# The random-feature attention ahead of the layers: key shift, sums, gate and orders rewritten

## The edit

The step lists are now one per engine, and GpSimd has one too. What differs in the steps:

- Each half tile of key logits is shifted by its own token's and head's maximum as soon as that is found, by GpSimd (`k_shift`), and exponentiated by half (`k_exp`). The factor exp(own maximum - half the squared norm - the head's maximum) is computed on 64 columns and multiplied into the values (`weights`, tile `vw`).
- `k_sum` writes one bank, `pS`: for each tile eight pairs of heads, each with 32 stationary columns and its own 128 feature columns, four pairs in four column groups. The eps share of the denominator comes from a reduction and a per-row constant instead of a matmul; `k_turn` is two transposes.
- Logits of keys and queries share a ring of four banks; the other small results have a ring of three. `phi` has three buffers.
- The gate is multiplied into Wo (`wog`) and into the bias; the residual is added by a matmul with the identity into the same bank. Gates are computed on GpSimd.
- `h_turn` and `proj_k` go by halves; the squares of the keys and several evictions change engine; the loads are cut and ordered anew; memsets of the layers' buffers move to later places in GpSimd's list.

```diff
+FIRST = {
+    "tensor": [
+        ("mod", 0), ("h_turn", 0), ("h_turn", 1), ("rows", 0), ("proj_k", 0), ("proj_k", 1), ("proj_q", 0),
+        ("k_logits", 0), ("k_logits", 1), ("k_logits", 2), ("k_logits", 3), ("q_logits", 0),
+        ("k_logits", 4), ("k_logits", 5), ("q_logits", 1), ("k_logits", 6), ("k_logits", 7), ("key_norm", 0), ("proj_v", 0),
+        ("q_logits", 2), ("q_turn", 0), ("q_logits", 3), ("q_turn", 1), ("head_max", 0), ("q_logits", 4),
+        ("q_turn", 2), ("head_spread", 0), ("q_logits", 5), ("q_turn", 3), ("k_sum", 0), ("k_sum", 1), ("k_sum", 2),
+        ("q_turn", 4), ("k_sum", 3), ("q_turn", 5), ("k_turn", 0),
+        ("q_num", 0), ("q_num", 1), ("q_back", 0), ("q_back", 1), ("ctx_turn", 0), ("q_back", 2), ("ctx_turn", 1),
+        ("out", 0), ("ctx_turn", 2), ("out", 1), ("out", 2),
+    ],
+    "scalar": [
+        ("silu", 0), ("h_turn", 0), ("proj_k", 0), ("proj_k", 1), ("k_logits", 0), ("k_logits", 1), ("k_logits", 2),
+        ("k_logits", 3), ("k_exp", 0), ("q_exp", 0), ("k_logits", 4), ("k_exp", 1), ("k_logits", 5), ("k_exp", 2),
+        ("q_exp", 1), ("k_logits", 6), ("k_exp", 3), ("k_logits", 7), ("q_turn", 0), ("q_exp", 2), ("k_exp", 4),
+        ("head_max", 0), ("q_turn", 1), ("q_exp", 3), ("k_exp", 5), ("q_turn", 2), ("q_exp", 4), ("k_exp", 6), ("weights", 0), ("q_turn", 3),
+        ("k_exp", 7), ("q_exp", 5), ("q_turn", 4), ("q_turn", 5), ("k_turn", 0), ("q_num", 0), ("ctx_turn", 0),
+        ("ctx_turn", 1), ("out", 0), ("ctx_turn", 2), ("out", 1), ("out", 2), ("casts", 0),
+    ],
+    "vector": [
+        ("stats", 0), ("silu", 0), ("h_norm", 0), ("mod", 0), ("h_turn", 1), ("rows", 0), ("proj_q", 0),
+        ("k_max", 0), ("k_max", 1), ("k_max", 2), ("k_max", 3), ("q_logits", 0), ("k_max", 4),
+        ("k_max", 5), ("q_logits", 1), ("k_max", 6), ("k_max", 7), ("all_max", 0), ("q_logits", 2), ("proj_v", 0),
+        ("head_max", 0), ("q_logits", 3), ("head_spread", 0), ("q_logits", 4), ("q_logits", 5), ("k_sum", 0), ("k_turn", 0), ("q_num", 1), ("q_back", 0),
+        ("q_back", 1), ("q_back", 2), ("out", 0), ("out", 1), ("out", 2),
+    ],
+    "gpsimd": [
+        ("zeros", 0), ("h_root", 0), ("zeros", 1), ("proj_k", 0), ("k_shift", 0), ("k_shift", 1), ("k_shift", 2),
+        ("k_shift", 3), ("k_shift", 4), ("k_shift", 5), ("k_shift", 6), ("k_shift", 7),
+        ("weights", 0), ("weights", 1), ("weights", 2), ("weights", 3), ("gates", 0), ("zeros", 2),
+        ("tables", 0), ("out", 0), ("out", 1),
+    ],
+}
...
+        order = FIRST["tensor"]
+        lr = Ring(sem("lg1_full"), [sem(f"lg1_read{i}") for i in range(4)], [psum(f"pL{i}") for i in range(4)],
+                  ("k_logits", "q_logits"), order)
+        tr = Ring(sem("tr1_full"), [sem(f"tr1_read{i}") for i in range(3)], [psum(f"pU{i}") for i in range(3)],
...
+                   "head_spread", "k_turn", "q_num", "q_back", "ctx_turn", "out"), order)
+        pS = psum("pS")
...
             sp.dma_start(x0[:], a["x"]).then_inc(in_x, 16)
+            sp.dma_start(att[:, :A_K], a["att"][:, :A_K]).then_inc(in_a, 16)
             sp.dma_start(consts[:, :C_SHIFT], a["consts"][:, :C_SHIFT]).then_inc(in_id, 16)
-            sp.dma_start(att[:, :A_RF], a["att"][:, :A_RF]).then_inc(in_w, 16)
+            sp.dma_start(att[:, A_K:A_RF], a["att"][:, A_K:A_RF]).then_inc(in_w, 16)
             sp.dma_start(att[:, A_RF:], a["att"][:, A_RF:]).then_inc(in_rf, 16)
+            sp.dma_start(brow[:], a["brow"].partition_broadcast(P)).then_inc(in_b, 16)
             sp.dma_start(consts[:, C_SHIFT:], a["consts"][:, C_SHIFT:]).then_inc(in_c, 16)
-            sp.dma_start(brow[:], a["brow"].partition_broadcast(P)).then_inc(in_b, 16)
             load_qkv(sp, a, big, sems, 0)
...
+                elif kind == "zeros" and i == 1:
+
+                    pool.wait_ge(hn_ready, NT)
+                    nc.gpsimd.memset(big["pBD"][:], 0.0)
+                    nc.gpsimd.memset(big["kT"][:, :, 0:WIN], 0.0)
+                    nc.gpsimd.memset(big["vp"][:, 0], 0.0)
+                    nc.gpsimd.memset(big["xT"][:, :, 0:1], 0.0)
+                elif kind == "proj_k":
+                    for j in range(2):
+                        tr.emptied(pool, "proj_k", j)
+                    nc.gpsimd.tensor_tensor(ksq[:], kT[:], kT[:], ALU.mult).then_inc(ksq_ready, 1)
+                elif kind == "k_shift":
+                    t, c = divmod(i, 2)
+                    pool.wait_ge(k_max, i + 1)
+                    part = lg[:, t, c * HALF:(c + 1) * HALF].rearrange("p (h f) -> p h f", f=NF)
+                    nc.gpsimd.tensor_tensor(part, part, bcast(mk[:, t, c * 8:c * 8 + 8], NF), ALU.subtract)\
+                        .then_inc(k_shifted, 1)
+                elif kind == "weights":
+                    pool.wait_ge(w_ready, 1)
+                    tr.emptied(pool, "proj_v", 0)
+                    nc.gpsimd.tensor_tensor(
+                        vw[:, i, :, 0:2 * (DH1 + 1)].rearrange("p g (k c) -> p g k c", k=2),
+                        vext[:, i].rearrange("p g (k c) -> p g k c", k=2),
+                        comb[:, i].rearrange("p (g k) -> p g k", k=2).unsqueeze(3).broadcast_to([P, HP, 2, DH1 + 1]),
+                        ALU.mult).then_inc(vw_ready, 1)
...
+                    nc.gpsimd.tensor_tensor(wog[:], att[:, A_O:A_O + D], modr[:, 0], ALU.mult).then_inc(gates_ready, 1)
+                    nc.gpsimd.tensor_tensor(brow[:, 1], modr[:, 0], brow[:, 1], ALU.mult).then_inc(gate_steps, 1)
+                    pool.wait_ge(gate_steps, 7)
+                    nc.gpsimd.tensor_tensor(xga[:], x0[:, 0:OWN], over_heads(brow[:, 1], OWN), ALU.add)\
+                        .then_inc(gates_ready, 1)
+                elif kind == "zeros":
+                    nc.gpsimd.memset(big["qBD"][:], 0.0)
+                elif kind == "tables":
...
+                elif kind == "k_exp":
+                    t, c = divmod(i, 2)
+                    act.wait_ge(k_shifted, i + 1)
+                    part = lg[:, t, c * HALF:(c + 1) * HALF]
+                    nc.scalar.activation(part, part, ACT.Exp).then_inc(k_exped, 1)
...
+                elif kind == "out":
+
+                    act.wait_ge(stat2, 2 * i + 1)
+                    nc.scalar.activation(x1s[:, i], tr.bank(kind, i)[:, 0:D], ACT.Copy).then_inc(tr.read(kind, i), 1)
...
+                elif kind == "h_norm":
+                    dve.wait_ge(rs_ready, 1)
+                    for j in range(NT):
+                        nc.vector.tensor_scalar(hn[:, j], x0[:, j], mv[:, j, 0:1], rs[:, j:j + 1], ALU.subtract, ALU.mult)\
+                            .then_inc(hn_ready, 1)
...
+                elif kind == "k_max":
+                    lr.emptied(dve, "k_logits", i)
+                    nc.vector.tensor_reduce(mk[:, t, c * 8:c * 8 + 8],
+                                            lg[:, t, c * HALF:(c + 1) * HALF].rearrange("p (h f) -> p h f", f=NF),
+                                            AX.X, ALU.max).then_inc(k_max, 1)
...
+                elif kind == "k_sum":
+
+                    dve.wait_ge(sums_full, 1)
+                    part = pS[:, 0:2 * P].rearrange("p (s f) -> p s f", f=NF)
+                    nc.vector.tensor_reduce(total[:], part, AX.X, ALU.add).then_inc(total_ready, 1)
+                    dve.wait_ge(total_ready, 1)
+                    dve.wait_ge(in_id, 16)
+                    nc.vector.scalar_tensor_tensor(ns[:].rearrange("p (s f) -> p s f", f=NF), bcast(total[:], NF),
+                                                   consts[:, C_DEN:C_DEN + 1], part, ALU.mult, ALU.add).then_inc(ns_ready, 1)
                 elif kind == "k_turn":
...
-                    if i == 0:
-                        tr.emptied(pe, "proj_v", 0)
-                    pe.wait_ge(e_ready, i + 1)
-                    for c in range(2):
-                        last = nc.tensor.matmul(pK[c][:], vext[:, i, 4 * c:4 * c + 4].rearrange("p g x -> p (g x)"),
-                                                lg[:, i, c * HALF:(c + 1) * HALF], start=(i == 0), stop=(i == NT - 1))
+                    pe.wait_ge(vw_ready, i + 1)
+                    for s in range(2):
+                        pe.wait_ge(k_exped, 2 * i + s + 1)
+                        for j in range(4):
+                            last = nc.tensor.matmul(pS[VCOLS * j:VCOLS * (j + 1), s * P:(s + 1) * P], vw[:, i, 4 * s + j],
+                                                    lg[:, i, (4 * s + j) * P:(4 * s + j + 1) * P],
+                                                    start=(i == 0 and s == 0), stop=True, skip_group_check=True)
                     if i == NT - 1:
-                        last.then_inc(n_ps, 1)
+                        last.then_inc(sums_full, 1)
                 elif kind == "k_turn":
...
+                    pe.wait_ge(gates_ready, 2)
+                    tr.free(pe, kind, i)
+                    nc.tensor.matmul(tr.bank(kind, i)[:, 0:D], ident, xga[:, i], start=True, stop=False)
```

(117 more changed lines are left out.)

283 lines of the change are left out of this document (118 added, 165 removed).

## The program it belongs to

```python
def _L0_attn_ref(x, Wq, bq, Wk, bk, Wv, bv, Wo, bo, Wrf):
    ...                        # B, L, DIM = 4, 512, 128; H, DH, NF = 16, 8, 64
    logits = jnp.einsum('bhld,hdf->bhlf', k, W0) - 0.5 * jnp.sum(k * k, axis=-1, keepdims=True)
    alpha = jax.nn.softmax(logits.reshape(B, H, L * NF), axis=2)
    alpha = alpha.reshape(B, H, L, NF)
    N = jnp.einsum('bhlf,bhld->bhfd', alpha, v)
    D = jnp.sum(alpha, axis=2)
    phi = jax.nn.softmax(jnp.einsum('bhld,hdf->bhlf', q, W0), axis=-1)
    num = jnp.einsum('bhlf,bhfd->bhld', phi, N)
    den = jnp.einsum('bhlf,bhf->bhl', phi, D)
    out = num / (den[..., None] + EPS)
    ctx = out.transpose(0, 2, 1, 3).reshape(B, L, DIM)
    return ctx @ Wo.T + bo
...
mod = (_silu(L0_c) @ L0_wmod).reshape(L0_c.shape[0], 6, 1, -1)
sa, ca, ga, sb, cb, gb = (mod[:, 0], mod[:, 1], mod[:, 2], mod[:, 3], mod[:, 4], mod[:, 5])
ga = (2 * (ga >= 0) - 1) * jnp.maximum(jnp.abs(ga), 0.25)
gb = (2 * (gb >= 0) - 1) * jnp.maximum(jnp.abs(gb), 0.25)
h = _layernorm(x, axis=-1) * (1 + ca) + sa
x = x + ga * _L0_attn_ref(h, ...)
h = _layernorm(x, axis=-1) * (1 + cb) + sb
x = x + gb * _L0_ffn_ref(h, ...)      # six layers: windowed attention, then a gated FFN
```

## Where the time went without the edit

| | |
|---|---|
| time, median of 3 runs | 430.81 us (429.89 to 432.74) |
| profiled execution, its time | 430.16 us |
| its span on the slowest core | 428.2 us (cores: 425.2 to 428.2) |
| mean granted clock of TensorE by core | 0.955 to 0.967 |
| busy: PE, DVE, ACT, POOL | 87%, 78%, 74%, 58% |
| last DMA data of the first loads | in the slice that ends at 25 us |
| chain that ended last, by engine | PE 61%, DVE 8%, issue 8%, POOL 5%, ACT 1% |

### One profiled run, no edit

How to read it: one execution, slowest core, us unless ns; L and a number is a source line. 1 busy time by engine, 2 the same in 40 slices (tenths; PEclk the granted TensorE clock), 3 DMA queues, 4 the chain that set the end, 5 groups by cost and what they waited for, 6 DMA issues and landing times.

```text
span 428.2 us, 10986 instructions; the slowest of 8 cores (425.2 to 428.2 us)
## 1 busy us (share of the span) xinstructions
PE 372.5 (87%) x3846; PEld 262.8 (61%) x3846; DVE 333.3 (78%) x765; ACT 317.6 (74%) x610; POOL 247.7 (58%) x259
## 2 busy tenths in 40 slices
PE   0694886579999999999999999999999999997874
PEld 0243352346666777767677766777767676765763
DVE  2288746589889898888989888898888989889423
ACT  1254311468889898998989889898988989888661
POOL 6101602486775857857578575877657776665400
PEclk9997776699999999999999999999999999999969
DMA  7920000026325354152251523614327131312300
GB/s 199 337 92 1 2 0 0 2 63 170 87 61 175 83 131 108 43 191 72 73 173 35 182 81 57 185 39 141 120 64 188 32 87 26 76 47 54 95 7 6
DMA packets 18053, 38.36 MB, mean 90 GB/s; under 512 B 4944, under 2 KB 6352, under 8 KB 17232
## 3 DMA queue, kind: packets, MB, share of 16 engines
q1 hardware_dynamic: 18000, 37.67, 32.4%
HBM read 19.37 MB, written 0.20 MB: 46 GB/s over the span
## 4 chain that ended last, share of the span: by engine, by line
PE 61%; DVE 8%; issue 8%; POOL 5%; ACT 1%; DVEq 0%; POOLq 0%
PE pH L1048 12%; PE pT L1098 9%; PE pT L1111 8%; PE pT L1057 8%; PE pT L1136 5%; PE pH L1071 5%; PE pT L1081 3%; PE pT L1146 3%; PE pT L1048 3%; POOL ts L782 2%; DVE den L968 2%; POOL ts L776 2%; DVE xn L993 1%; PE pT L1129 1%; PE pT L1041 1%
## 5 line engine op out<-in xcount | busy, mean ns | idle before, releaser
L776 POOL TENSOR_TENSOR ts<-u 128x512 f32<-128x512 f32 x72 | 91.1, 1275 | 38.6 <-DVE u L946 38.6
L782 POOL TENSOR_TENSOR ts<-ts,rs 128x512 f32<-128x512 f32 x72 | 74.9, 1042 | 43.4 <-DVE rs L936 40.8
L1048 PE MATMUL pH<-w,xT 128*128 128x512 f32 x144 | 72.7, 611 | 0.6 <-ACT xT L828 0.6
L788 POOL TENSOR_TENSOR pr<-pr,den 128x512 f32<-128x512 f32 x36 | 37.6, 1044 | 29.9 <-DVE den L971 29.9
L943 DVE TENSOR_TENSOR u<-pH,tab 128x512 f32<-128x512 f32 x72 | 48.9, 679 | 3.5 <-ACT sq L835 3.5
L835 ACT ACTIVATE sq<-pH 128x512 f32<-128x512 f32 x72 | 39.3, 595 | 15.5 <-PE pH L1048 15.1
L1071 PEld LDWEIGHTS pH<-kT,qBD 128*64 128x64 f32 x1152 | 37.3, 140 | 19.0 <-issue 11.0
L946 DVE TENSOR_TENSOR u<-pH,tab 128x512 f32<-128x512 f32 x72 | 48.8, 678 | 0.0
L1098 PEld LDWEIGHTS pT<-pBD,vp 128*64 128x64 f32 x1152 | 38.0, 142 | 15.5 <-issue 15.5
L1057 PE MATMUL pT<-consts,ts 128*128 128x128 f32 x288 | 42.3, 279 | 5.2 <-POOL ts L782 5.2
L818 ACT ACT_TABLE_LOAD x35 | 44.9, 1283 | 0.6
(11 more groups left out here) (162 smaller groups left out, 674.8 us busy)
## 6 DMA issues: line engine op xcount, KB each, us to landing
vp<-vb SPq DMA_DIRECT2D x276, 64.0 KB, 2.0
w<-in_Wqkv SPq DMA_DIRECT2D x6, 1536.0 KB, 8.7
ffn<-in_ffn SPq DMA_DIRECT2D x6, 537.0 KB, 8.9
wo<-in_Wo SPq DMA_DIRECT2D x6, 512.0 KB, 6.6
rows<-in_rows SPq DMA_DIRECT2D x6, 192.0 KB, 5.4
consts<-in_consts SPq DMA_DIRECT2D x1, 648.0 KB, 11.4
att<-in_att SPq DMA_DIRECT2D x1, 577.5 KB, 7.0
att<-in_att SPq DMA_DIRECT2D x1, 576.0 KB, 8.5
```

Of the source, the lines that this page charges most:

```text
L776: nc.gpsimd.tensor_tensor(ts[:, h, j], u1[:, h, j], u2[:, h, j], ALU.add).then_inc(added[i], 1)
L782: nc.gpsimd.tensor_tensor(part, part, bcast(rs[:, h, 8 * j:8 * j + 8], DH), ALU.mult)\
L1048: nc.tensor.matmul(ring.bank(kind, m, i)[:], xT[:, l % 2, t * P:(t + 1) * P], w[:, l % 2, c * HALF:(c + 1) * HALF], start=True, stop=True) ...
```

## A guess before measuring

The prediction took VectorE to bound the logits in the serial first block. Query sums starting 20 us earlier, including 6 us from the start, with 0.6 us of tail gating possibly eaten by waits, gave 411 us, range 404 to 418.

## On the chip

The kernel now needs 2.8% less time.

The changed kernel takes 419.18 us (median of 4 runs) against 431.15 us for the kernel before in the same comparison: ratio 0.9719, interval 0.9678 to 0.976, so 12 us less where 20 were forecast. The measured time lies above the stated range of 404 to 418 us. One of the four executions was disturbed; every ratio here is of undisturbed executions alone, while the medians are of all.

The account below looks back on a forecast made before the run.

Parts of the forecast that it names:

- the start: First block up to the first key logits: these start at 13 us instead of 19.0, 6 us gained.
- running the shift and the exponentials beside the logits: Middle of the first block: key shift (4 to 6 us) and exponentials run beside VectorE's logits work, GpSimd taking eight half tiles.
- the cost of the sums: Key sums in the first block: 32 matmuls of 32 columns take 4 to 7 us instead of 9.53, half hidden.
- the way from the sums to the query sums: Eviction, turning and the eps matmul before the query sums: about 2.5 us instead of 4.5.
- the small gain in the tail: Last tile of the first block: 0.6 us of gating saved, which waits in the other order may eat.
- VectorE bounds the logits: Logits of the first block: VectorE's eight maxima (5.1 us), six maximum-subtraction pairs (8.2 us) and 2 to 3 us small operations stay.
- the middle: First block from logits to query sums: query sums start at 37 to 38 us, 20 us earlier.
- The rival: In-order queues lock, GpSimd's list ends last, layers begin at lower clock: 432 us; chances 0.03 within 1%, 0.02 slower.

## Review

### Why the gain came, and why it was 12 us and not 20

**The main cause of the gain.** The first block, the random-feature attention, hands over to the layers 12.4 us earlier on the slowest core (67.62 to 55.20 us), and the layers pass most of it on (360.6 us from there to the end before, 362.0 after). Half comes from the start: the kernel before with the new start alone took 0.9865 of its time, 5.8 us less. The rest is the key path behind the last maximum, read from the rows, as no run took its parts one by one. From the moment the heads' maxima are spread to the query sums (the matmuls that apply the keys' sums to the queries' features) it took 16.8 us before and 10.1 after. Of this the sums, with the gaps in them, fell from 9.5 to 4.8 us, and the way from them to the query sums from 4.5 to 1.9. The wait until the first sum did not shrink (2.7 us before, 3.4 after), so running the shift and the exponentials beside the logits gained nothing there. Left as they were, they could have held up the end of the shorter sums, as before the last exponential ended 7.2 us behind the spread maxima; this is argued from the rows and not shown.

**Right: the start.** The forecast moved the first key logits from 19.0 to 13 us; they came at 13.18. The four normalisations took 2.98 us beside GpSimd's memset and 1.11 us without it (2.74 to 4.19 us against 1.11 to 1.12 over the cores). The Trainium skill, GPSIMD Engine Reference, section 1 (Specifications), says that GpSimd shares its SBUF interfaces with VectorE and that VectorE instructions in a 2-port mode or with two SBUF inputs contend with it; these durations agree with such contention, and no row shows in which mode the normalisations ran.

**Right: the cost of the sums** of keys against values (forecast 4 to 7 us, 3.87 measured; but half of it was to be hidden, and on the slowest core all of it came behind the last logits), of the way from the sums to the query sums (2.5 forecast; 44.03 to 45.90 is 1.9), and the small gain in the tail (0.6 forecast, 1.0 measured).

**Wrong: "VectorE bounds the logits".** The forecast took the middle from VectorE's durations and let the query sums begin at 37 to 38 us. They began at 45.90 on the slowest core. There TensorE's granted clock was 0.50, its 1.2 GHz level, from 20.2 to 44.1 us; from 20 to 44 us it had work in 23.5 of the 24 us, while VectorE was busy in 11. The terms that the forecast named add up to 33 to 35 us only, so 2 to 5 us of its 37 to 38 have no source. In the kernel before, the slowest core's clock had held at full level until about 38 us, so the durations read there did not carry over. Just before the fall TensorE had stood idle for 0.9 us, but it did so on all eight cores, and four of them kept the full level until 28 to 30 us. During the low stretch it ran transposes, short matmuls and 64-row matmuls, four of them alone at 2.07 us each.

**Shown by raising the clock.** With 8 matmuls whose results nobody reads in TensorE's list, and with GpSimd's memset of qBD and the rope tables moved ahead of its weights (the values multiplied by the keys' factor, which replaces the old shift), the clock stayed at full level on all cores until the query sums were done (the first fall came at 47.5 us). The query sums began at 37.7 to 39.8 us, and the kernel took 411.3 us, ratio 0.9537 against 0.9635 with the move of memset and tables alone: 4 us for the clock, net of the added matmuls' own work. The cores of the changed kernel say the same without added work: from the first key logits to the factor it took 20.5 to 22.6 us where the clock fell at 20 to 21 us and 18.3 to 18.7 where it fell at 28 to 30, against 18.1 with the clock held. That the query sums then came near the forecast's 37 to 38 us does not make VectorE the bound: at full clock it was busy in 9.7 to 10.8 of the 16 us from 20 to 36 us, and TensorE in 14.7 to 14.8. The Trainium skill, TensorE: Matmul & The Clock Gate, Part 1, says that the clock is throttled by default and activity releases it. The added matmuls agree with that. A high busy share in the rows went with the low level all the same: 23.5 of 24 us in a stretch that stayed low. With 16 such matmuls and no move the clock held too, until 47.8 us or later, but the time was 418.12 us, ratio 0.9685, not told from the changed kernel's 0.9719: the extra work ate the gain.

**Missed: who ends the block.** The forecast named GpSimd's long list only in its rival, and its sum had no term for it. On all eight cores the layers began 16.47 to 16.50 us after GpSimd began the weights, whatever the clock: 1.6 us of weights, 7 us of gates, a memset of 3.51, tables of 2.23, roots of 1.09 and the barrier. GpSimd had idled up to 11.7 us ahead of it. With memset and tables moved into that idle time the kernel took 416.01 us, ratio 0.9635 against 0.9719, 3.6 us of 431; 1.0 to 2.4 us of it are seen in the block, where the layers then began 14.1 to 15.5 us after the weights. The two repairs together, this move and the 8 added matmuls, brought back 7.8 of the missing 8.2 us.

**The rival** (queues that lock each other, GpSimd's list ending last, the low clock, everything given back) named both mechanisms and overrated their sum: they took 8 us of 20. It put the low clock at the layers' start, and the clock fell in the middle of the block.

**The spread.** One core of eight had the low stretch of 24 us, the others 10 to 17, and the metric takes that core: its layers began at 55.2 us, the median core's at 51.4. With the 8 added matmuls and the move the slowest was at 48.1 and the median at 46.6.

**Still open.** The clock fell at 20 to 21 us on four cores and at 28 to 30 on the others, in one execution of one program; no run shows what decides it. With the move and the query logits side by side in pairs TensorE was busy 10 to 12 of the 16 us from 20 to 36 us instead of 13.5 to 16, and the ratio was 0.9601, but its interval overlaps that of the move alone (0.9635), and the weights came at 32 to 36 us. On all cores, at either level of the clock, 2.95 us passed between the factor and the weights, with other exponentials ahead of the factor's in ScalarE's list; another order of that list was not tried. The 1.4 us lost in the layers go with their clock: in that execution the layers took 359.2 us on the two cores with some 14.5 us at the low level and 361.7 to 362.5 us on the six with 20 to 25 us. No run shows why those stretches differ.

### To carry to other kernels

When a change makes a stage denser, compute its TensorE durations at both levels of the granted clock; read the clock of the same stretch per core, and expect it to fall somewhere else than before. For a serial block that ends in a barrier, add up each queue's own list from the last event it waits for: a constant difference on all cores points to the queue, and its work without inputs belongs ahead of that event. A few matmuls that nobody needs can pay for the clock: 8 gained 4 us here, while 16 cost as much as they gave back.

### What the runs showed of the hardware

- The granted clock can stay at 0.50 for 24 us while TensorE's rows are busy in 23.5 of them; it differs by core in the same execution (10 to 24 us low).
- Two 64-row matmuls in the two halves of the array run beside each other: with two query logits side by side, four passes took 2.08 us at 0.50 and 1.15 us at full clock, where two passes alone took 2.07 and 1.12. The Trainium skill, TensorE: Matmul & The Clock Gate, Part 3, says that small matmuls in different tiles of the array run concurrently, and the trace agrees.
- 64 passes of 128 columns with 32 stationary columns, in four column groups, took 3.87 us at half clock (2.79 us for the first 48), and the first 48 took 1.52 us at full clock (core 5 of the run with 16 added matmuls).
- The granted clock reads 1.00 from 5 to 19 us on every core of every run, but the first durations do not bear this out. The same two passes, at a reading of 1.00 both times, in the changed kernel and later in the kernel before:

```profile
8.19 2.07 PE L527 MATMUL pU<-att,csilu 128*128 128x512 f32 x2 [0.21 <-DMA att<-in_att]
```

```profile
26.74 1.12 PE L485 MATMUL pU<-att,csilu 128*128 128x512 f32 x2
```

The forecast had counted the first matmuls at the lower rate, and its start came out.
